# A selective scan with copies moved to VectorE and a ring of four decays

**Profiler page.** One profiled execution on the slowest core, in us unless ns is written; L12 is line 12 of the kernel. 1 busy time (PEld: TensorE's weight loads), 2 busy tenths in 40 slices (PEclk: granted clock), 3 DMA queues, 4 the chain that ended last, 5 costly groups with the idle time before them and its releaser, 6 DMA issues.

```text
span 3516.6 us, 70442 instructions
## 1 busy us (share of the span) xinstructions
PE 3076.9 (87%) x21944; PEld 2674.0 (76%) x21944; DVE 2871.4 (82%) x3123; ACT 3087.7 (88%) x6821; POOL 2942.1 (84%) x1552
## 2 busy tenths in 40 slices
PE   8788898898988899898988989899898889988776
PEld 5567787787777788787877878778777778877765
DVE  2259988899888988789987998879988899789885
ACT  1279999999889999899998998999988999999995
POOL 0059988899888998889888998889988899899995
PEclk6689999999999999999999999999999999999999
DMA  4011111111111111111111111111111111111111
GB/s 168 0 37 45 46 41 47 40 52 43 41 47 47 45 44 41 46 47 46 42 40 49 48 45 40 48 39 52 44 40 48 47 45 43 42 42 44 53 48 27
DMA packets 163039, 162.55 MB, mean 46 GB/s; under 512 B 17610, under 2 KB 156874, under 8 KB 162644
## 3 DMA queue, kind: packets, MB, share of 16 engines
q1 hardware_dynamic: 162644, 157.69, 16.2%
HBM read 154.44 MB, written 3.18 MB: 45 GB/s over the span
## 4 chain that ended last, share of the span: by engine, by line
POOL 30%; PE 27%; issue 25%; ACT 12%; DVE 6%; POOLq 1%; DVEq 0%; ACTq 0%; DMA 0%; SPq 0%
POOL hst L409 23%; POOL uBT L418 7%; PE ps L1228 6%; PE ps L1244 6%; ACT dA L584 5%; PE ps L997 4%; ACT uBT L570 3%; DVE hst L899 3%; PE ps L1006 2%; PE ps L1066 2%; PE ps L1044 1%; PE ps L1117 1%; PE ps L1053 1%; PE ps L1127 1%; PE ps L1134 0%
## 5 line engine op out<-in xcount | busy, mean ns | idle before, releaser
L409 POOL TENSOR_TENSOR hst<-hst,C_sb 128x1024 f32<-128x1024 f32 x1024 | 2430.1, 2390 | 324.4 <-DVE hst L899 317.8
L899 DVE TENSOR_TENSOR_SCAN hst<-dA,ps 128x512 f32<-128x512 f32 x2048 | 2383.1, 1203 | 258.9 <-ACT dA L584 138.8
L584 ACT ACTIVATE dA<-dt,A 128x255 f32<-128x255 f32 x4096 | 1781.3, 501 | 105.9 <-DVE hst L899 100.4
L1228 PE MATMUL ps<-ident,uBT 128*128 128x128 f32 x8192 | 1276.2, 280 | 149.1 <-DVE hst L899 112.1
L1244 PE MATMUL ps<-ident,hst 128*128 128x128 f32 x8192 | 1274.9, 279 | 146.8 <-POOL hst L409 144.7
L1228 PEld LDWEIGHTS ps<-ident,uBT 128*128 128x128 f32 x8192 | 993.8, 145 | 283.0 <-DVE hst L899 146.2
L1244 PEld LDWEIGHTS ps<-ident,hst 128*128 128x128 f32 x8192 | 972.2, 144 | 209.3 <-POOL hst L409 207.9
L570 ACT ACTIVATE uBT<-uT,BT 128x512 f32<-128x512 f32 x1536 | 1046.7, 715 | 31.5 <-PE ps L1228 30.6
L418 POOL TENSOR_TENSOR uBT<-uT,BT 128x512 f32<-128x512 f32 x512 | 554.9, 1084 | 207.9 <-ACT uT L527 200.2
L485 ACT ACTIVATE probs<-ps,nmax 128x128 f32<-128x128 f32 (+1 forms) x256 | 105.4, 422 | 91.1 <-DVE nmax L770 91.1
L1066 PE MATMUL ps<-qk 32*128 32x256 f32 (+1 forms) x512 | 163.0, 400 | 0.6 <-DVE v L746 0.6
(11 more groups left out here) (143 smaller groups left out, 2150.7 us busy)
## 6 DMA issues: line engine op xcount, KB each, us to landing
C_sb<-c_dram SPq DMA_DIRECT2D x1024, 128.0 KB, 2.9
gate_l<-gate_rows_dram SPq DMA_DIRECT2D x16, 256.0 KB, 3.7
x_att<-in_x_dram SPq DMA_DIRECT2D x8, 256.0 KB, 3.2
w<-in_L_cond_W_dram SPq DMA_DIRECT2D x2, 1024.0 KB
out_dram<-x_glu SPq DMA_DIRECT2D x8, 256.0 KB, 3.1
wg<-in_L_cond_mlp_w_dram SPq DMA_DIRECT2D x3, 512.0 KB, 11.4
w_xp<-_L_cond_fwd_xproj_w_dram SPq DMA_DIRECT2D x1, 1280.0 KB, 12.5
w_xp<-_L_cond_bwd_xproj_w_dram SPq DMA_DIRECT2D x1, 1280.0 KB, 15.1
```

The source lines that it names most:

```text
L409: pool.tensor_tensor(h, h, C_sb[:, n % FED:n % FED + 1, :].to_broadcast([P, KI, NB]), ALU.mult).then_inc(hC_ready.sem, 1)
L584: done = act.activation(dA[:, n % NT, c, lo:hi], dt[:, d, c, lo:hi], ACT.Exp, scale=A[:, d, c, n:n + 1])
L899: dve.tensor_tensor_scan(pair(hst[:, n % NR]), pair(dA[:, n % NT]), ps[:, BANK_U + (2 * n + e) % (2 * NT), :][:, way], 0.0, ALU.mult, ALU. ...
L1228: last = pe.transpose(ps[:, BANK_U + (2 * n + e) % (2 * NT), o:o + P], uBT[:, n % NF, j, c * P:(c + 1) * P], ident[:, :])
```

**Starting point.**

| | before |
|---|---|
| time, median of 3 runs | 3508.55 us |
| the profiled execution: time, span | 3518.37 us, 3516.6 us |
| PE busy (TensorE) | 3076.9 us, 87% |
| DVE busy (VectorE) | 2871.4 us, 82% |
| ACT busy (ScalarE) | 3087.7 us, 88% |
| POOL busy (GpSimd) | 2942.1 us, 84% |
| chain that ended last | POOL 30%, PE 27%, issue 25%, ACT 12%, DVE 6% |
| mean busy share of the DMA engines | about 16% |

**Task.**

```python
xs = _silu(xs)
dt = softplus(proj[..., :D_INNER] + dt_bias)
A = -exp(A_log)
def step(hst, ins):
    dt_t, B_t, C_t, x_t = ins
    dA = exp(dt_t[:, :, None] * A)
    hst = hst * dA + (dt_t * x_t)[:, :, None] * B_t[:, None, :]
    return (hst, einsum('bds,bs->bd', hst, C_t))
y = ys + xs * Dskip
return y * silu(z) @ out_w
```

**Patch.**

- `dA` has four buffers (NT = 4) and ScalarE writes the decays two states ahead (AHEAD = 2), with one state ahead and two buffers before. The PSUM inputs keep two states, under the name NU.
- Three kinds of copy out of PSUM go from ScalarE to VectorE, at the same step of the plan: the modulated rows of each norm (`hT`, `hT_ssm`), the transposed `uT`, and the transposed gated output `gT`.
- The edge column of a decay is zeroed for four channels in one instruction in each of the four buffers; it was two instructions of two channels in each of two buffers.
- To make room, `o_sb` shares the memory of `hT`, `g_tok` that of `gT`, and `mods` and `silu_col` that of `dt`.
- In the first block VectorE waits for the modulations in ScalarE's place.

```diff
-    NT = 2
-    NF, LEAD = 4, 3
+    NT, NU = 4, 2
+    NF, LEAD, AHEAD = 4, 3, 2
...
-        zeros = sb("zeros", [P, 2])
+        zeros = sb("zeros", [P, KI])
...
+        o_sb = hT[:, :, :].rearrange("p k n -> p (k n)").rearrange("p (j d) -> p j d", d=D)
+        g_tok = gT[:, :, :].rearrange("p k n -> p (k n)").rearrange("p (j n) -> p j n", n=DI)
...
-        scan_done, hC_ready, y_mm = flow("scan_done", 2, 4), flow("hC_ready", 1, FED), flow("y_mm", 1, NR)
+        scan_done, hC_ready, y_mm = flow("scan_done", 2, 2 * NT), flow("hC_ready", 1, FED), flow("y_mm", 1, NR)
...
@@ ScalarE @@
-                    if i == 5:
-                        act.wait_ge(xnT_mm[s].sem, xnT_mm[s].at(b, 1))
-                        for c in range(KD):
-                            col = bass.ds(b, 1)
-                            last = act.activation(dst[:, c, :], ps[:, BANK_P, c * NB:(c + 1) * NB], ACT.Identity,
-                                                  bias=mod_shift[:, s, c, col], scale=mod_scale[:, s, c, col])
-                        last.then_inc(hT_ready[s].sem, 1)
...
-                    if i == 22:
-                        act.wait_ge(uT_mm.sem, uT_mm.at(p, 1))
-                        act.activation(uT[:, d], ps[:, BANK_P:BANK_P + 2, :].rearrange("p a n -> p (a n)"), ACT.Copy).then_inc(uT_ready.sem, 1)
...
-                    if i == 1:
-                        act.wait_ge(gT_mm.sem, gT_mm.at(p, 1))
-                        act.activation(gT[:, :, :].rearrange("p k n -> p (k n)"), ps[:, BANK_P:BANK_P + 2, :].rearrange("p a n -> p (a n)"),
-                                       ACT.Copy).then_inc(gT_ready.sem, 1)
...
                 if r_known(p, n) >= NT:
-                    act.wait_ge(scan_done.sem, scan_done.at(p * NS + n, e + 1 - 2 * NT))
-                if n < NT:
-                    act.activation(dA[:, n, 2 * e:2 * e + 2, edge], zeros[:, :], ACT.Copy)
+                    act.wait_ge(scan_done.sem, scan_done.at(p * NS + n, (2 if n < NT else e + 1) - 2 * NT))
+                if n < NT and e == 0:
+                    act.activation(dA[:, n, :, edge], zeros[:, :], ACT.Copy)
...
-                    if n + 1 < NS:
-                        decays(p, d, n + 1, e)
+                    if n + AHEAD < NS:
+                        decays(p, d, n + AHEAD, e)
                     elif not last:
-                        decays(p + 1, 1 - d, 0, e)
+                        decays(p + 1, 1 - d, n + AHEAD - NS, e)
...
@@ VectorE @@
+                    if i == 5:
+                        dst = hT_ssm if s == LN_SSM else hT
+                        dve.wait_ge(xnT_mm[s].sem, xnT_mm[s].at(b, 1))
+                        dve.sem_inc(hT_turns)
+                        for c in range(KD):
+                            col = bass.ds(b, 1)
+                            last = dve.tensor_scalar(dst[:, c, :], ps[:, BANK_P, c * NB:(c + 1) * NB], mod_scale[:, s, c, col],
+                                                     mod_shift[:, s, c, col], ALU.mult, ALU.add)
+                        last.then_inc(hT_ready[s].sem, 1)
...
+                    if i == 22:
+                        dve.wait_ge(uT_mm.sem, uT_mm.at(p, 1))
+                        dve.tensor_copy(uT[:, d], ps[:, BANK_P:BANK_P + 2, :].rearrange("p a n -> p (a n)")).then_inc(uT_ready.sem, 1)
...
+                    if i == 1:
+                        dve.wait_ge(gT_mm.sem, gT_mm.at(2 * b + d, 1))
+                        dve.tensor_copy(gT[:, :, :].rearrange("p k n -> p (k n)"),
+                                        ps[:, BANK_P:BANK_P + 2, :].rearrange("p a n -> p (a n)")).then_inc(gT_ready.sem, 1)
```

More of the change, by code:

```diff
@@ L183, in cond_transformer_mamba_kernel @@
         ones_row, ones_bias = ones[0:1, :], ones[NS:NS + 1, :]
-        zeros = sb("zeros", [P, 2])
+        zeros = sb("zeros", [P, KI])
         skip_diag = sb("skip_diag", [P, 2, KI, P])
-        silu_col = sb("silu_col", [P, KD, B])
-        mods = sb("mods", [P, 8, KD, B])
         mod_scale = sb("mod_scale", [P, 4, KD, B])
@@ L207, in cond_transformer_mamba_kernel @@
         xn = probsT[:, :].rearrange("p (j d) -> p j d", d=D)
-        o_sb = sb("o_sb", [P, TT, D])
         prime = sb("prime", [P, 6])
@@ L214, in cond_transformer_mamba_kernel @@
         sz = sb("sz", [P, 2, TT, DI])
-        g_tok = sb("g_tok", [P, TT, DI])
         dt = sb("dt", [P, 2, KI, NB])
@@ L229, in cond_transformer_mamba_kernel @@
         oT = v
+        o_sb = hT[:, :, :].rearrange("p k n -> p (k n)").rearrange("p (j d) -> p j d", d=D)
+        g_tok = gT[:, :, :].rearrange("p k n -> p (k n)").rearrange("p (j n) -> p j n", n=DI)
+        mods = dt[:, 1, 0, 0:8 * KD * B].rearrange("p (i k b) -> p i k b", k=KD, b=B)
+        silu_col = dt[:, 1, 1, 0:KD * B].rearrange("p (k b) -> p k b", b=B)
         hidden = qk
@@ L249, in cond_transformer_mamba_kernel @@
         att_mm, att_mods, wqk_ready, skip_ready = map(sem, ("att_mm", "att_mods", "wqk_ready", "skip_ready"))
-        offset_turns, pool_turns = sem("offset_turns"), sem("pool_turns")
+        offset_turns, hT_turns = sem("offset_turns"), sem("hT_turns")
         gate0_in, gate1_in = flow("gate0_in", 16), flow("gate1_in", 16)
@@ L443, in _, with norm @@
             act.wait_ge(consts_ready, 7)
-            def norm(b, s, dst):
+            def norm(b, s):
                 for i in range(STEPS["norm"]):
@@ L524, in prepare @@
                         act.activation(dt[:, d], channels(uT[:, d]), ACT.Ln).then_inc(log_ready.sem, 1)
-                    if i == 22:
-                        act.wait_ge(uT_mm.sem, uT_mm.at(p, 1))
-                        act.activation(uT[:, d], ps[:, BANK_P:BANK_P + 2, :].rearrange("p a n -> p (a n)"), ACT.Copy).then_inc(uT_ready.sem, 1)
                     yield
             def post(p):
-                for i in range(STEPS["post"]):
-                    if i == 1:
-                        act.wait_ge(gT_mm.sem, gT_mm.at(p, 1))
-                        act.activation(gT[:, :, :].rearrange("p k n -> p (k n)"), ps[:, BANK_P:BANK_P + 2, :].rearrange("p a n -> p (a n)"),
-                                       ACT.Copy).then_inc(gT_ready.sem, 1)
-                    yield
+                yield from idle(STEPS["post"])
             def glu(b):
@@ L546, in layer0 @@
             def layer0(b):
-                yield from norm(b, LN_ATT, hT)
+                yield from norm(b, LN_ATT)
                 yield from idle(STEPS["qkv"])
@@ L551, in layer0 @@
                 yield from idle(STEPS["proj"])
-                yield from norm(b, LN_MLP, hT)
+                yield from norm(b, LN_MLP)
                 yield from up(b)
                 yield from idle(STEPS["down"])
-                yield from norm(b, LN_SSM, hT_ssm)
+                yield from norm(b, LN_SSM)
             def close(b):
-                yield from norm(b, LN_GLU, hT)
+                yield from norm(b, LN_GLU)
                 yield from glu(b)
@@ L624, in period @@
                 scan_pass(b, 1, backwards, plan, not has_next)
[L626 to L630, removed]
+            for _ in layer0(0):
+                pass
             act.wait_ge(ssm_in, N_SSM)
@@ L639, in _ @@
                 forcing(0, 0, n)
-            for e in range(2):
-                decays(0, 0, 0, e)
+            for n in range(AHEAD):
+                for e in range(2):
+                    decays(0, 0, n, e)
             period(0, False, True)
@@ L899, in state @@
                     dve.tensor_tensor_scan(pair(hst[:, n % NR]), pair(dA[:, n % NT]),
-                                           ps[:, BANK_U + (2 * n + e) % (2 * NT), :][:, way], 0.0, ALU.mult, ALU.add).then_inc(scan_done.sem, 1)
+                                           ps[:, BANK_U + (2 * n + e) % (2 * NU), :][:, way], 0.0, ALU.mult, ALU.add).then_inc(scan_done.sem, 1)
                 return state
@@ L928, in _ @@
                     setup_attention()
+                if i == STEPS["norm"] - 2:
+                    dve.wait_ge(att_mods, 1)
                 if i == heads_at + STEPS["heads"] - 1:
                     setup_rest()
+                    dve.wait_ge(mods_ready, 1)
             for _ in prepare(0, 0):
@@ L1222, in force @@
                         pe.wait_ge(uBT_pooled.sem, uBT_pooled.at(p, n // 2 + 1))
-                if r_known(p, n) >= NT:
-                    pe.wait_ge(scan_done.sem, scan_done.at(r, e + 1 - 2 * NT))
+                if r_known(p, n) >= NU:
+                    pe.wait_ge(scan_done.sem, scan_done.at(r, e + 1 - 2 * NU))
                 for c in range(2 * e, 2 * e + 2):
@@ L1227, in force @@
                         o = c % 2 * NB + j * P
-                        last = pe.transpose(ps[:, BANK_U + (2 * n + e) % (2 * NT), o:o + P], uBT[:, n % NF, j, c * P:(c + 1) * P], ident[:, :])
+                        last = pe.transpose(ps[:, BANK_U + (2 * n + e) % (2 * NU), o:o + P], uBT[:, n % NF, j, c * P:(c + 1) * P], ident[:, :])
                 last.then_inc(uB_ready.sem, 1)
```

**Forecast.** The prediction took VectorE and ScalarE, holding each other up through a ring of two decays, to set the pace. 3508 us - 90 (ring) - 20 (ScalarE's relief) + 50 (VectorE's added work and waits) = 3448, predicted as 3450, range 3380 to 3515 us.

**Outcome.** Change in run time: -0.42%.

The changed kernel takes 3497.47 us (median of seven runs, 3484.92 to 3498.17); the kernel before takes 3508.63 us in the same comparison. The ratio is 0.9958, with a 95% interval of 0.9940 to 0.9975: 11 us or 0.4% faster. The profiled execution took 3498.17 us, with a span of 3496.4 us.

A forecast was written before the change was run, and what follows sets the result against it.

The forecast's parts named there:

- the gain from the ring: Scan loop: four decay buffers filled two states ahead give back 90 us of VectorE's wait for decays.
- The step that failed: Scan loop: of VectorE's 138.8 us idle until ScalarE's decays, two thirds, 90 us, go with the ring of four.
- The step ahead of it: Scan loop: VectorE and ScalarE set the pace, holding each other up through two decay buffers (waits 138.8 and 100.4 us).
- The copies: PSUM copies moved to VectorE: 65 us off ScalarE gains 20 us; 143 us of copies and waits on VectorE costs 50 us.
- The waits that were to move, 78 us: Before the moved copies: waits on TensorE's transposes, 48.8 + 25.4 + 3.8 us, pass from ScalarE to VectorE.
- The term for ScalarE's relief: Moved copies: 65 us comes off ScalarE, but only a third, 20 us, shows, where ScalarE sets the pace.
- The rival: Scan loop: VectorE limits; decays' wait becomes `uBT` waits; two thirds of 143 us paid for 60 gained; 3540 us; slower 0.14.

**Why the prediction was right in direction and wrong in size.**

**The time.** Forecast were 3450 us in a range of 3380 to 3515 us, with faster by over 0.2% as the likely case. Measured were 3497.5 us against 3508.6 us. The direction is right, the gain is 11 us where 58.5 us were forecast. That the direction held is in part luck: the gain from the ring was forecast 75 us too large, and the moved copies, forecast as a net loss of 30 us, turned out to be a gain when made alone.

**The main cause.** VectorE's wait for ScalarE's decays did not set the pace by itself: when it was made shorter, other waits grew in its place. With the ring of four decays alone and the copies back on ScalarE, this wait fell by 103 us (138.8 to 36.0 us), and the time by only 14.5 us (3512.1 to 3497.6 us). The wait for TensorE's transposes of `uBT` came up instead (99.4 to 145.6 us), and so did the wait for ScalarE at the softplus step (38.7 to 78.2 us); these two took back 86 of the 103 us. Nor was ScalarE's work as a whole worth what the forecast had for it, 90 us through the ring and 20 us through the copies. With half of the decays left out of the kernel before, 692 us less work for ScalarE, the time fell by 51 us, to 3462.0 us against 3513.4 us. There the wait for decays fell from 138.8 to 69.3 us, and the wait for `uBT` grew from 99.4 to 132.6 us. The change, which takes some 70 us of work off ScalarE, got 11 us.

**The step that failed: two thirds of the decays' wait, 90 us, were to come back.** That the wait goes was right: it fell to 36.0 us with the ring alone and to 16.5 us with the whole change. That its length is then gained was wrong: 14.5 us came back by the ring. In one pass of the kernel with the ring alone, VectorE came to the preparation of the next pass 5 us earlier, ScalarE was busy there for 32.65 of 33 us, and 3 us of the 5 were lost again. The second state of lead has a part in this wait: with four buffers filled only one state ahead it was 37.7 us, where the whole change has 60.1 us. But then the wait for decays was 74.3 us, and from first to last scan the two kernels took nearly the same, 3237.5 and 3239.7 us. So the sum of VectorE's waits stayed while their releasers changed.

**The step ahead of it: VectorE and ScalarE, holding each other up through two buffers, set the pace.** This was read from idle times by releaser, and it is wrong, as work of the other two engines counts too. With half of GpSimd's products left out of the changed kernel it took 3385.3 us, with half of TensorE's sums of `hst` 3409.4 us, each in a single run. Per microsecond of the engine's busy time left out that is 0.10 us (112 of 1,093) for GpSimd and 0.26 us (88 of 339) for TensorE; half of the decays, left out of the kernel before, gave 0.07 us (51 of 692). These are means over large cuts, and the first microseconds of a cut may be worth more; the cut on GpSimd also took 55 us off VectorE's busy time. Against that, 54.8 us of VectorE work added ahead of the moved copies cost 36 us, 0.66 us each. That price is for work added at a few steps, not for work left out over the loop, and no run took work off VectorE, so it doesn't rank VectorE with the other three. The profile before had a warning: of the chain of work that ended last, 30% lay on GpSimd and 27% on TensorE, 12% on ScalarE and 6% on VectorE.

The Trainium skill, page "Perfetto Trace Analysis", section "Identifying the Most-Contended Engine", says to optimize the engine with the highest occupancy first. Here the measurement decides against it: that engine is ScalarE (88%), and half of its decays gave less per microsecond left out than the cuts on GpSimd and TensorE. The same page, section "Optimization Strategy", says that the most-contended engine may change over time, and that a kernel may be optimized within each such regime. The trace agrees: in the pass with the ring alone TensorE was busy for 24.00 of 24 us in one stretch and ScalarE for 32.65 of 33 us in the next.

**The copies: 20 us gained on ScalarE, 50 us lost on VectorE, 30 us net loss.** The prices were nearly right: 70.1 us of busy time on VectorE where 65 us were forecast, 1.2 us for a copy of 128 x 1024 as forecast, and 0.53 us for a norm's rows of 256 elements (0.42 us forecast). The net was not: the copies alone gave 3500.7 us against 3512.1 us, 11.5 us faster, and on top of the ring nothing by the medians (3497.5 us with both, 3497.6 us with the ring alone). The waits that were to move, 78 us, moved only in part: VectorE stood idle 33.1 us before these operations. The term for ScalarE's relief was too small. If the 70.1 us on VectorE cost 0.66 us each, 46 us, then a net gain of 11.5 us puts the relief at some 58 us; this is an estimate from the two prices, and no run has the relief alone. And this relief acts on the same wait as the ring: the decays' wait was 138.8 us before, 82.9 us with the copies moved, 36.0 us with the ring, 16.5 us with both. So the two parts can't be added: alone they gave 11.5 and 14.5 us, together 11 us. In the profiled executions, from first to last scan, it was 12.6 and 14.9 us alone and 20.6 us together, also less than the sum.

On the price of such a copy, the Trainium skill, page "VectorE: DVE Perf Modes", section "Why PSUM operands drop a tier", says that float32 read from PSUM runs at VectorE's basic rate. The trace agrees: in the changed kernel copies from PSUM of 128 x 256, 128 x 512 and 128 x 1024 took 411, 689 and 1,213 ns, about 1 ns for each further element, while the one copy of 128 x 512 float32 from SBUF took 420 ns. ScalarE had copied the same 128 x 1024 from PSUM in 1,028 ns.

**The rival** (VectorE is the limit, the decays' wait turns into waits for TensorE, and two thirds of 143 us are paid for 60 us gained, 3540 us) had its mechanism half right. The decays' wait did turn into waits for TensorE's transposes, and work added on VectorE did cost two thirds of its length. But the moved copies did not make the kernel slower.

What stays open: why a state takes what it takes when no engine is full over the loop. In every variant that keeps all of GpSimd's and TensorE's work, TensorE waits about 140 us for GpSimd, GpSimd some 270 to 340 us for VectorE and VectorE 100 to 145 us for TensorE. That these three hold each other in a circle is argued from these waits and from the two cuts; no run changed the depth of the rings between them, neither the two states of PSUM inputs nor the four buffers of `hst`.

**What to carry to other kernels.**

When four engines are each 82 to 88% busy and tied by short rings, the idle time that a profile puts down to one releaser is not the gain to be had: other releasers can stand just behind it. Here 103 us of such a wait gave 14.5 us by a deeper ring, and 69.5 us of it gave 51 us when work was left out. Price the work before moving it, by one kernel that leaves part of it out or adds some at the step in question, as the price depends on the step and not only on the engine. And two changes that relieve one wait are not to be added up.

**What the runs showed that was not expected.**

- Taking 692 us of work off the engine with the highest busy share gave 51 us, while 54.8 us added to the one with the lowest cost 36 us.
- With four buffers, the wait for decays could stand at 74.3 us (filled one state ahead) or 16.5 us (two ahead), and from first to last scan the two kernels took 3237.5 and 3239.7 us.
- GpSimd's products lengthened VectorE's work. With half of each product left out, VectorE's busy time fell by 55 us, and its product of 128 x 1024 float32 in the preparation of a pass took 1,218 instead of 2,140 ns.
- The start varies between executions with the same instructions, and TensorE's clock varies with it. Up to the first scan the changed kernel and the one with half of TensorE's sums left out are the same, but their first scans began at 213.5 and 203.7 us. From 150 to 200 us the mean granted clock was 0.76 in the first and 0.86 in the second, between its two levels (1.2 and 2.4 GHz). In the profile of the kernel filled one state ahead the first scan began at 204.5 us, with 0.87. This 9 us is as large as the difference between its median and that of the changed kernel.
